# A later fold of each tile and another order of the last matmuls in a recommendation tower on eight cores

## The diff under test

`ROLES` are redistributed: tiles 2 to 5 have 7 D and one V where they had 8 D. The fold of a tile moves from slots 2 to 5 of the next tile to slots 7 to 10, and the rounding of h1, the block diagonal and the G product move with it. The two subtractions for the low part of W1 that GpSimd did go to VectorE. In the last tile, the first fold add is issued ahead of the last quad, a V quad is added one slot later instead of three, G is copied half by ScalarE and half by VectorE, the G product waits for the low part of h1 only at its third term, and two of the four first linear parts (h0 and dense) come behind the second half of layer 2, as does the first transpose `h2_turn(0)`.

```diff
 YBANKS = 5
 TMPS = 4
 ROLES = [
-    "DDDPFPVPDPPDPDVD",
-    "DFPPVPDPPVPDPDDD",
-    "FPDPPDPDPDPDPDDD",
-    "FPDPPDPDPDPDPDDD",
-    "FPDPPDPDPDPDPDDD",
-    "FPDPPDPDPDPDPDDD",
-    "FPDPPDPDPDPDPDDD",
-    "FPPDPPDPDPDDVDVD",
+    "DDFPPDPVPDPPDVPD",
+    "FPDPPVPDPDPVPDPD",
+    "FDPDPVPDPDPDPDPD",
+    "FDPDPVPDPDPDPDPD",
+    "FDPDPVPDPDPDPDPD",
+    "FDPDPVPDPDPDPDPD",
+    "FDPDPDPDPDPDPDDD",
+    "FPPDPDPDPDVDVVDD",
 ]
 ROLE = "".join(ROLES)
 FIRST_D = [t * QUADS + ROLES[t].index("D") for t in range(TILES)]
@@ -102,13 +102,10 @@
 WHOLE_QUADS = 11
 
 EARLY = -1
-HIGH_AT = [-1, -1, -1, -1, -1, 0, 9, 8]
-LOW_AT = [-1, -1, 0, 7, 1, 9, 11, 10]
-POOL_CHUNKS = [2, 5]
+HIGH_AT = [-1, -1, -1, -1, -1, 0, 7, 9]
+LOW_AT = [-1, -1, 0, 3, 1, 6, 9, 11]
 HIGH_ORDER = sorted(range(CHUNKS), key=lambda c: HIGH_AT[c])
 LOW_ORDER = sorted(range(CHUNKS), key=lambda c: LOW_AT[c])
-POOL_LOWS = [c for c in LOW_ORDER if c in POOL_CHUNKS]
-DVE_LOWS = [c for c in LOW_ORDER if c not in POOL_CHUNKS]
 HIGH0_AFTER = 3
 BASE1_AT = 0
 PRODUCTS0_AFTER = 7
@@ -138,14 +135,14 @@
...
-FOLD_SLOTS = [2, 3, 4, 5]
-H1_SLOT = 6
-G_SLOT = 11
-BD_SLOT = 14
+FOLD_SLOTS = [7, 8, 9, 10]
+H1_SLOT = 11
+G_SLOT = 13
+BD_SLOT = 12
 
 SH = S // 2
-LIN1_BEFORE = 1
-H1_BEFORE = 0
+LIN1_BEFORE = 2
+EARLY_FOLD = SLOTS - 2
 L2_FROM = 126
 L2_STEP = 5
 COLS = P // SH
...
 
 def v_slot(k):
-    return min(k + ADD_LAG, (k // QUADS + 1) * QUADS - 1)
+    t = k // QUADS
+    return min(k + (ADD_LAG if t < TILES - 1 else 1), (t + 1) * QUADS - 1)
...
             def g_out(t):
 
                 act.wait_ge(g_ready, t + 1)
-                for half in range(2):
+                for half in range(2 if t < TILES - 1 else 1):
                     s0 = t * TS + half * TS // 2
                     copy(gbuf[:, :, s0:s0 + TS // 2].rearrange("p i s -> p s i"), g_halves[half].rearrange("p (s i) -> p s i", i=F),
                          g_taken)
...
             h1_high(TILES - 1)
             act.wait_ge(l2_ready, 1)
             copy(h2part[:, 0, :], l2_out[0], h2part_ready)
-
-            act.wait_ge(g_ready, TILES)
+            g_out(TILES - 1)
+            act.wait_ge(g_taken_last, 1)
             copy(h1sum[:], small[:, 0:S], h2sum_ready)
-            g_out(TILES - 1)
             act.wait_ge(l2_ready, 2)
             copy(h2part[:, 1, :], l2_out[1], h2part_ready)
             act.wait_ge(top_in, TOP_LOADED)
...
                 t, q = k // QUADS, k % QUADS
                 e, acc = ACC_INDEX[k], acc_d[:, t % 2, :]
                 dve.wait_ge(y_ready, k + 1)
+                if k == SLOTS - 1:
+                    dve.wait_ge(fold, 4 * t + 1)
...
                 acc = acc_d[:, t % 2, :]
                 if step < 2:
 
+                    last = t == TILES - 1
                     if step == 0:
-                        dve.wait_ge(acc_half, 2 * accs_by(t + 1))
+
+                        dve.wait_ge(acc_half, 2 * (accs_by(t + 1) - last))
                         dve.wait_ge(act_quad, acts_by(t + 1))
                     else:
                         dve.wait_ge(fold, 4 * t + 1)
+                        if last:
+                            dve.wait_ge(acc_half, 2 * accs_by(t + 1))
                     dve.wait_ge(pool_add[step], 16 * adds_by(t + 1, step))
                     nc.vector.tensor_tensor(acc, acc, acc_p[:, t % 2, step, :], ALU.add).then_inc(fold, 1)
                 elif step == 2:
...
+                if s == EARLY_FOLD:
+                    fold_step(TILES - 1, 0)
...
-            for step in range(4):
+            for step in range(1, 4):
                 fold_step(TILES - 1, step)
             h1_low(TILES - 1)
+            dve.wait_ge(g_ready, TILES)
+            s0 = S - TS // 2
+            nc.vector.tensor_copy(gbuf[:, :, s0:S].rearrange("p i s -> p s i"), g_halves[1].rearrange("p (s i) -> p s i", i=F)
+                                  ).then_inc(g_taken_last, 1)
             dve.wait_ge(h2turned, 1)
             nc.vector.tensor_copy(h2sum[:], h2_out).then_inc(h2sum_ready, 1)
...
             def g_product(t):
 
-                pe.wait_ge(h1_lo_ready, t + 1)
+                pe.wait_ge(h1_hi_ready, t + 1)
                 pe.wait_ge(bd_ready, 2 * (t + 1))
                 if t >= 1:
                     pe.wait_ge(g_taken, 2 * t)
                 terms = ((h1_hi, bd_hi), (h1_hi, bd_lo), (h1_lo, bd_hi))
                 for e, (left, right) in enumerate(terms):
+                    if left is h1_lo:
+                        pe.wait_ge(h1_lo_ready, t + 1)
 
                     for half in range(2):
                         rows = slice(half * P // 2, (half + 1) * P // 2)
...
+            g_product(TILES - 1)
             pe.wait_ge(top_in, TOP_LOADED)
             pe.wait_ge(h0_summed, NG)
             all_m = range(H1 // P)
-            for m in all_m:
-                if m == LIN1_BEFORE:
-                    g_product(TILES - 1)
-
+
+            def lin1_first(m):
                 bank_free(SLOTS - 1 - (SLOTS - 1 - m) % YBANKS)
                 cols = slice(m * P, (m + 1) * P)
                 nc.tensor.matmul(yq[:, m, 0:S], wt1_sb[:, 0, cols], h0sum[:], start=True, stop=False)
                 nc.tensor.matmul(yq[:, m, 0:S], wt1d_sb[:, cols], dense_t[:], start=False, stop=False)
 
-            pe.wait_ge(h2sum_ready, 1)
-            h2_bank = YBANKS - 1
-            bank_free(SLOTS - 1 - (SLOTS - 1 - h2_bank) % YBANKS)
-            h2_turn(0)
-            for m in range(H1_BEFORE):
-                lin1_h1(m)
-
-            pe.wait_ge(g_taken, 2 * TILES)
+            for m in range(LIN1_BEFORE):
+                lin1_first(m)
+
+            pe.wait_ge(g_taken, 2 * TILES - 1)
+            pe.wait_ge(g_taken_last, 1)
             for i in range(F):
                 layer2(1, i)
 
+            for m in range(LIN1_BEFORE, H1 // P):
+                lin1_first(m)
+            pe.wait_ge(h2sum_ready, 1)
             pe.wait_ge(ones_ready, 1)
             for half in range(H2 // P):
                 nc.tensor.matmul(lin2_out[half * S:(half + 1) * S, :], ones[:], bt2_sb[:, half * P:(half + 1) * P],
                                  start=True, stop=False)
-            for m in range(H1_BEFORE, H1 // P):
+            for m in all_m:
                 lin1_h1(m)
+            h2_bank = YBANKS - 1
+            bank_free(SLOTS - 1 - (SLOTS - 1 - h2_bank) % YBANKS)
+            h2_turn(0)
             h2_turn(1)
             pe.wait_ge(h2sum_ready, 2)
             for m in all_m:
```

More of the change, by code:

```diff
@@ L280, in tower @@
         w1_hi_ready = sem("w1_hi_ready")
-        w1_lo_dve = sem("w1_lo_dve")
-        w1_lo_pool = sem("w1_lo_pool")
+        w1_lo_ready = sem("w1_lo_ready")
         w2_in = sem("w2_in")
@@ L312, in tower @@
         g_taken = sem("g_taken")
+        g_taken_last = sem("g_taken_last")
         l2_ready = sem("l2_ready")
@@ L434, in _ @@
             sp.wait_ge(w1_hi_ready, CHUNKS)
-            sp.wait_ge(w1_lo_dve, len(DVE_LOWS))
-            sp.wait_ge(w1_lo_pool, len(POOL_LOWS))
+            sp.wait_ge(w1_lo_ready, len(LOW_ORDER))
             bring_base(3)
@@ L457, in lookup @@
                                              ).then_inc(looked_up[g], 16)
[L459 to L463, removed]
             def block_diagonal(t):
@@ L509, in _ @@
                 lookup(g, k)
-            for c in POOL_LOWS:
-                if LOW_AT[c] == EARLY:
-                    w1_low(c)
             pool.wait_ge(consts_in, 16 * 3)
             for s in range(SLOTS):
-                for c in POOL_LOWS:
-                    if LOW_AT[c] == s:
-                        w1_low(c)
                 if s % QUADS == BD_SLOT:
@@ L667, in w1_low @@
                 nc.vector.tensor_tensor(w1_lo[:, cols], stage[c].rearrange("p i n -> p (i n)"), w1_hi[:, cols].bitcast(F32),
-                                        ALU.subtract).then_inc(w1_lo_dve, 1)
+                                        ALU.subtract).then_inc(w1_lo_ready, 1)
             def turn(g, n):
@@ L774, in _ @@
                 product(0, n)
-            for c in DVE_LOWS:
+            for c in LOW_ORDER:
                 if LOW_AT[c] == EARLY:
@@ L880, in quad @@
                 for c in CHUNKS_AT.get(k, ()):
[L882 to L885, removed]
+                    pe.wait_ge(w1_lo_ready, LOW_ORDER.index(c) + 1)
                 if k >= YBANKS:
```

## The computation

```python
def _cin_layer(x0, xi, W):            # W: (F0*Fi, 128)
    Wr = W.reshape(F0, Fi, Fn)
    return jnp.einsum('bid,bjd,ijn->bnd', x0, xi, Wr)
...
e = jnp.stack([tbl_f[ids[:, f]] for f in range(64)], axis=1)     # (512, 64, 16)
h, outs = e, []
for W in (W0, W1, W2):                                           # three layers, 128 wide
    h = _cin_layer(e, h, W)
    outs.append(h)
x = jnp.concatenate(outs, axis=1).sum(axis=-1)                   # (512, 384)
x = jnp.concatenate([x, dense_ctx], axis=-1)                     # (512, 400)
y = relu(relu(x @ W_top1 + b_top1) @ W_top2 + b_top2) @ W_top3   # (512, 1)
```

## The kernel as it stood

| what | value |
|---|---|
| time, median of 3 runs | 206.8 us (206.25 to 207.18) |
| the profiled execution | 206.87 us, span of its slowest core 205.1 us |
| spans of the 8 cores | 199.5 to 205.1 us |
| TensorE busy (PE) | 173.7 us, 85% |
| VectorE busy (DVE) | 148.1 us, 72% |
| ScalarE busy (ACT) | 110.5 us, 54% |
| GpSimd busy (POOL) | 95.2 us, 46% |
| mean granted TensorE clock, slowest core | 0.883 |

### Profiler output for the unedited kernel

How to read it: one execution, slowest core, us unless ns; L and a number is a source line. 1 busy time by engine, 2 the same in 40 slices (tenths; PEclk the granted TensorE clock), 3 DMA queues, 4 the chain that set the end, 5 groups by cost and what they waited for, 6 DMA issues and landing times.

```text
span 205.1 us, 3354 instructions; the slowest of 8 cores (199.5 to 205.1 us)
## 1 busy us (share of the span) xinstructions
PE 173.7 (85%) x966; PEld 130.6 (64%) x966; DVE 148.1 (72%) x471; ACT 110.5 (54%) x365; POOL 95.2 (46%) x108
## 2 busy tenths in 40 slices
PE   7905989489899996997499989989991999995995
PEld 3305835367588774785287658867881778784883
DVE  1129998987999967994697999999926668863002
ACT  2026299624876794066476675679672459723001
POOL 3854884926884378855333423615324453340000
PEclk9975799958999999799679999999997579997579
DMA  5997930654207968799597617805598752750000
GB/s 94 271 255 238 288 120 3 108 97 77 38 8 133 168 120 254 162 199 231 135 210 144 110 30 125 147 11 102 107 310 153 130 103 38 133 90 0 3 0 0
DMA packets 17286, 25.36 MB, mean 124 GB/s; under 512 B 3171, under 2 KB 9572, under 8 KB 17268
## 3 DMA queue, kind: packets, MB, share of 16 engines
q0 software_dynamic: 7648, 12.33, 36.6%
q1 hardware_dynamic: 9620, 12.83, 21.1%
HBM read 12.30 MB, written 0.00 MB: 60 GB/s over the span
## 4 chain that ended last, share of the span: by engine, by line
DMA 31%; PE 28%; POOL 12%; issue 12%; DVE 11%; ACT 5%; DVEq 0%; POOLq 0%; ACTq 0%
DMA acc_p<-tmp 26%; POOL raw L455 8%; PE l0bank L854 6%; DMA raw<-tables_dram,idx 3%; PE yq L896 3%; PE yq L897 3%; PE yq L898 3%; PE gx L903 3%; DVE z L385 3%; DVE acc_d L734 2%; PE yq L893 2%; POOL acc_p L488 2%; DVE z_lo L698 1%; ACT w_hi L534 1%; DVE acc_d L756 1%
## 5 line engine op out<-in xcount | busy, mean ns | idle before, releaser
L488 POOL DMA_DIRECT2D acc_p<-tmp x46 | 41.2, 904 | 70.5 <-ACT tmp L584 36.1
L584 ACT ACTIVATE tmp<-yq,xs 128x128 f32<-128x128 f32 x208 | 58.8, 388 | 25.0 <-DMA acc_p<-tmp 9.6
L734 DVE SCALAR_TENSOR_TENSOR acc_d<-yq,xs,acc_d 128x128 f32<-128x128 f32 x208 | 57.3, 344 | 10.0 <-PE yq L898 8.9
L896 PE MATMUL yq<-w_hi,h_hi 128*128 128x512 f32 x117 | 53.6, 458 | 6.4 <-DVE acc_d L734 5.9
L897 PE MATMUL yq<-w_lo,h_hi 128*128 128x512 f32 x117 | 48.0, 410 | 0.0
L898 PE MATMUL yq<-w_hi,h_lo 128*128 128x512 f32 x117 | 47.9, 409 | 0.0
L455 POOL DMA_INDIRECT raw<-tables_dram,idx x32 | 33.5, 1047 | 8.0 <-issue 7.3
L854 PE MATMUL l0bank<-z,w 128*128 128x128 f32 (+1 forms) x124 | 29.8, 376 | 4.5 <-DVE z L385 3.9
L896 PEld LDWEIGHTS yq<-w_hi,h_hi 128*128 128x128 f32 x117 | 23.7, 202 | 11.8 <-DVE acc_d L734 7.0
L854 PEld LDWEIGHTS l0bank<-z,w 128*128 128x128 f32 x124 | 22.8, 232 | 11.7 <-issue 4.5
L898 PEld LDWEIGHTS yq<-w_hi,h_lo 128*128 128x128 f32 x117 | 23.3, 199 | 5.5
(11 more groups left out here) (94 smaller groups left out, 234.3 us busy)
## 6 DMA issues: line engine op xcount, KB each, us to landing
acc_p<-tmp POOLq DMA_DIRECT2D x46, 256.0 KB
w_sb<-w_dram SPq DMA_DIRECT2D x8, 512.0 KB, 4.7
w_sb<-w_dram SPq DMA_DIRECT2D x16, 256.0 KB
w<-wt_dram SPq DMA_DIRECT2D x1, 768.0 KB
w<-w0a_dram SPq DMA_DIRECT2D x1, 704.0 KB
gbuf<-w0b_dram SPq DMA_DIRECT2D x1, 640.0 KB
raw<-tables_dram,idx POOLq DMA_INDIRECT x32
z<-wt_dram SPq DMA_DIRECT2D x1, 512.0 KB
```

Source lines behind the costliest of these rows:

```text
L488: nc.gpsimd.dma_start(acc_p[:, t % 2, chain, :], tmp[:, TMP_INDEX[k] % TMPS, :], accum_op=ALU.add).then_inc(pool_add[chain], 16)
L584: ins = nc.scalar.activation(out[:, m * N:(m + 1) * N], yq[:, k % YBANKS, m * N:(m + 1) * N], ACT.Copy, scale=xs[:, t, i:i + 1])
L734: ins = nc.vector.scalar_tensor_tensor(out=acc[:, cols], in0=yq[:, k % YBANKS, cols], scalar=xs[:, t, i:i + 1], in1=acc[:, cols], op0=ALU. ...
L896: nc.tensor.matmul(bank, h0_hi[:, g % 2, lhs], w1_hi[:, rhs], start=True, stop=False)
```

## Forecast, written ahead of the run

TensorE was taken to set the pace, busy for 173.7 of 205.1 us. Gains of 4 us in the middle and 1.9 us in the tail, sum 5.9 us, gave 200.9 us, between 197.8 and 204.5.

## On the chip

The kernel now needs 3.5% more time.

The changed kernel takes 214.3 us (median of 4 runs, 212.7 to 216.4) where the kernel before takes 206.5 us (205.8 to 207.2). The ratio is 1.035 (95% interval 1.025 to 1.045). The profiled execution took 213.17 us; its cores span 202.3 to 210.0 us, before 199.5 to 205.1. In every run of the changed kernel four to eight cores were granted about 0.81 of TensorE's clock for long stretches. Cores 0 to 3 of the profiled execution were not, and they too are slower than before (202.3, 204.5, 204.1 and 210.0 us, before 200.9, 201.5, 199.5 and 201.9), so that this clock does not explain the whole loss.

What follows compares the result with a forecast made beforehand.

Steps and rivals of the forecast that it cites:

- the one that put the roles at nothing: VectorE, middle of the kernel: one accumulation less, one plain add more in most tiles and two early subtractions from GpSimd about cancel.
- the gain of 4 us at the fold: Fold of a tile: five slots later, VectorE's 4.38 us DMA wait and TensorE's 4.19 us idle go; 4 us counted.
- a wrong reading: Whole kernel: TensorE, busy 173.7 of 205.1 us, stands still only where a bank of `yq` is not freed in time.
- the granted clock to rise: Stretch at the fold, granted clock 0.83 after 1.00: part of the slow clock was expected to go with the gap.
- The tail: End of the kernel: 1.4 us from fold add, its DMA wait and G's first products, plus 0.5 us; 1.9 us together.
- half of 1.42 us, 0.60 and 0.29 us: Tail: first fold add and its DMA wait move ahead of the last quad, G's first products skip the subtraction; together 1.4 us.
- The moved linear parts: Before the second half layer: two of the linear parts and one transpose move behind it; 0.5 us.
- The rival named: VectorE or ScalarE falls behind, late fold collides with the group's products, gaps return with colder clock: 208.5 us; chance of slower 0.07.

## Review

### Why the prediction was wrong

The forecast was 200.9 us; measured were 214.3 us. The kernel has three parts of the change that can be put in one by one: the new tail, the new slots (fold, rounding, G product) and the rest (roles and W1 subtractions).

| kernel | time | waits before G | all waits of TensorE in the body | mean span above 0.87 |
|---|---|---|---|---|
| before | 206.5 to 207.5 us | 0.5 us | 12.7 us | 201.5 to 202.6 us |
| new tail alone | 204.5 us | 0.2 us | 12.5 us | 199.7 us |
| tail and slots | 203.7 us | 9.0 us | 12.8 us | 196.9 us |
| and the new roles of tiles 2 to 6 | 209.8 us | 13.9 us | 16.5 us | 202.8 us |
| the same, G at slot 15 instead of 13 | 203.9 us | 1.3 us | 7.2 us | 197.5 us |
| whole change | 214.3 us | 10.5 us | 13.0 us | 206.2 us |
| whole change, G at slot 15 | 208.5 us | 0.6 us | 4.8 us | 201.3 us |
| whole change, roles of tiles 0 to 6 as before | 206.7 us | 9.8 us | 13.2 us | 197.4 us |
| whole change, W1 subtractions as before | 211.4 us | 13.6 us | 16.9 us | 205.3 us |

"Waits before G" are TensorE's waits before the G products of tiles 0 to 6, mean of the cores in the traced run; the body is from 12 us before the first of these products to the last product. The whole change was traced with four cores near 0.81 of the clock, with G at slot 15 with six, and the new roles of tiles 2 to 6 with G at slot 15 with four cores there for half of their time; on these cores TensorE comes later and waits less, so that their sums are somewhat too low. The last column is the mean span of the cores whose mean granted clock was above 0.87.

**The step that turned the sign is the one that put the roles at nothing.** The forecast said that VectorE's one accumulation less, its one plain add more and the two W1 subtractions "about cancel", and gave ScalarE's extra quad no term in the sum. With new tail and new slots the kernel took 203.7 us; with the new roles of tiles 2 to 6 added it took 209.8 us. In the whole change, the old roles of tiles 0 to 6 alone bring the time from 214.3 to 206.7 us.

**The other step that failed is the gain of 4 us at the fold.** The fold's own wait does go away, as forecast: VectorE waited 13.9 us in front of fold adds before and 0.2 us after. The step said that TensorE's idle time there (4.19 us at one place) would go with it. It looked only at the wait in front of the fold, and not at the first user of the fold's result. The change puts the low part of h1 at slot 12 and the G product at slot 13 of TensorE, where it had been slots 7 and 11: one slot apart instead of four. With five banks TensorE runs up to five quads ahead. By the kernel's own order, the G product at slot 13 may come up once quad 8 is out of its bank, while the fold's last step stands in slot 10 of VectorE; before, it came up behind quad 6, and the last step stood in slot 5. So TensorE comes to G before h1 is rounded and subtracted, and stands in nearly every tile. With tail and slots TensorE's waits for banks fell from 6.2 to 0.9 us a core and those for layer 0 from 6.0 to 2.9 us, more than the 4 us counted; the waits before G grew from 0.2 to 9.0 us, and the sum stayed, 12.5 and 12.8 us. The time moved only from 204.5 to 203.7 us. That the mean span fell by 2.8 us fits the clock: TensorE spent 5.3 us less at half speed, an estimated 2.7 us of work.

**The main cause of the loss is the G product one slot behind its operand, with the new roles making the wait longer.** Moving G from slot 13 to 15, and nothing else, brings the whole change from 214.3 to 208.5 us (ratio 1.035 to 1.006), and the kernel with the new roles of tiles 2 to 6 from 209.8 to 203.9 us. A microsecond of wait before G is not a microsecond of time: in the second case 12.6 us of them went, 9.3 us of all waits, and 5.9 us of time. Whether the new roles still cost something with G at slot 15 is open, since the old roles were not run so.

How the roles lengthen the wait is known in part. No full engine is behind it: VectorE and ScalarE are both less busy than before (26.35 and 21.45 of 30 us between 120 and 150 us in the whole change; before, 29.33 and 22.93). Of the 4.9 us that the roles of tiles 2 to 6 add, 3.7 us lie between the rounding of h1 and VectorE's subtraction, and 1.2 us in ScalarE's queue, mostly in one product. There the rounding, 0.32 us long, stands behind the quad of slot 10; in the changed kernel this quad waited 5.96 us for a `tmp` buffer to come back from an accumulating DMA, and TensorE stood 4.24 us. That queue is not new, however: the rounding began 0.68 us after h1 on average before and 0.71 us after. Nor does a later G cure it: with G at slot 15 such a quad waited 7.08 us, and TensorE stood 3.58 us for the bank that it held. Why VectorE comes later to the subtraction with the new roles is open: adding the V quad earlier took 212.4 us and moving GpSimd's block diagonal out of the way 210.1 us, both against 209.8.

TensorE's stop lets the banks run empty, and the two other engines wait in turn (VectorE 22.9 us for TensorE, before 8.9 us).

The forecast also began from a wrong reading: TensorE did not stand still only for banks of `yq`. On the slowest core of the kernel before it waited 6.4 us for these (5.9 us for VectorE, 0.5 us for ScalarE), and 16.6 us for operands of layer 0 from VectorE (7.0, 5.7 and 3.9 us).

**The clock does not simply follow the waits.** The forecast expected the granted clock to rise. The time that TensorE spent at its lower level, 1.2 GHz, was 37.5 us in the kernel before (mean of the cores), 32.9 us with the new tail alone, 27.6 us with the slots, 38.1 us with the new roles of tiles 2 to 6, and 31.2 us with those and G at slot 15. The Trainium skill, page TensorE: Matmul & The Clock Gate, section HAM oscillation — how this bites in real kernels, describes a loop of stalls and a falling clock. The traces agree with it in part: the roles brought longer waits and more time at the lower level together, and the late G took both back; but the slots brought 8.8 us of waits before G, no fewer waits in all, and less time at the lower level. How much waits and clock each cost alone was not tried. On top of this, cores near 0.81 of the clock span 3.2 us more than the others in the changed kernel (209.4 against 206.2 us).

**The rest of the loss lies in the early tiles, and is not settled.** Putting the W1 subtractions back as before in the full change gave 211.4 us instead of 214.3, but on the cores above 0.87 of the clock the mean span moved only from 206.2 to 205.3 us. Making the same move with the old roles took the time from 203.7 to 206.7 us, and the mean span from 196.9 to 197.4 us. So on an average core the subtractions are worth under 1 us; the 3 us are those of the slowest cores. The new roles of tiles 0 and 1 are the step from 209.8 to 211.4 us (mean span 202.8 to 205.3 us), in time no more than the spread of the runs. What the trace of the changed kernel shows of it is the path of the second group's rows:

```profile
37.66 1.16 POOL raw L452
...
39.08 0.80 POOL raw L452
...
40.63 1.05 POOL acc_p L479
...
41.95 3.97 DMA raw<-tables_dram,idx
...
52.34 1.80 DMA xb<-raw
...
54.86 0.47 PE l0bank L829 x2
```

This is its chain of waits on core 3 (start, length, what). The last lookups stand among the adds of tile 0 in GpSimd's queue, and TensorE waits 4.2 us for the rows that they bring. As a mean of the cores this wait is 0.1 us before, 3.8 us in the changed kernel and 0.6 us with the W1 subtractions put back. TensorE's waits between 20 and 62 us are however the same in the last two (6.5 and 6.7 us): others take its place.

**The tail was right in kind and too small in size.** Forecast 1.9 us, measured 3.1 us (204.5 against 207.5 us with the tail alone). The terms were also added up wrongly: half of 1.42 us, 0.60 and 0.29 us make 1.6 us, not 1.4. In the trace with the tail alone the last G product ends 2.1 us sooner (mean of the cores), where the forecast had these 1.4 us. The moved linear parts were sized at 0.5 us: the half layer follows G 2.7 us sooner, and what comes behind its start takes 1.9 us longer. In the full change the half layer also runs wholly at a granted clock of 1.00 (3.70 us; 6.12 us at 0.59 before); with the tail alone it does not yet (4.9 to 6.4 us).

**The warning had the right shape.** The rival named was that gaps come back elsewhere with a colder clock, at 208.5 us, with a chance of 0.07. Its mechanism was a fuller VectorE or ScalarE and a collision with the layer-0 products; what came was a wait at G, and the loss was larger. It should have had a larger chance: the distance between the producer's slot and the user's slot had shrunk from four to one, in plain sight in the diff.

### What to carry to other kernels

When work is moved later to hide a wait, look at who uses its result first, and count the slots between the two on the engines' queues: a wait taken from the producer comes back at the consumer if that distance shrinks. A short operation (here 0.32 us of rounding and 0.29 us of subtraction) inherits the delay of whatever stands ahead of it in its engine's queue, though the engine is idle for part of the time. That costs where another engine comes to the result before it is there, and giving that engine two slots more took most of the cost away. Busy shares don't show this; the list of waits by line does. And a term that is said to cancel deserves a run of its own: this one was worth 6 us.

### What the runs showed of the hardware

A VectorE operation with two operands in SBUF took several times its length where GpSimd ran an elementwise operation at the same time. In the changed kernel on core 0 the 0.29 us subtraction of h1 took 1.41 us beside the block diagonal; in the run with new tail and slots two products of 0.28 us took 2.64 us beside a 2.46 us subtraction of GpSimd:

```profile
149.03 1.41 DVE L697 TENSOR_TENSOR h_lo<-h,h_hi 128x128 fp32r<-128x128 f32 x1
149.35 0.93 POOL L469 TENSOR_TENSOR bd_lo<-xs_lo,half_mask 128x256 fp32r<-128x256 f32 x1
```

```profile
20.84 2.64 DVE L387 TENSOR_TENSOR z<-xa_turned,xb_turned 128x128 f32<-128x128 f32 x2
20.87 2.46 POOL L464 TENSOR_TENSOR w_lo<-w_sb,w_hi 128x1024 fp32r<-128x1024 f32 x1 [2.77 <-ACT w_hi L536]
```

The Trainium skill, page SBUF — State Buffer, section SBUF: two separate sides, says that the two engines take one port pair in turn for whole instructions when VectorE reads two inputs from SBUF and GpSimd reads SBUF as well; both traces agree. It was not the main cause here: with the block diagonal moved out of the way the waits before G fell from 13.9 to 12.2 us, but the kernel still took 210.1 us, against 209.8. Taking the W1 subtractions off GpSimd takes such overlaps away as well, and the kernel was not faster for it.
